# Sharing the copies of turned probability blocks between ScalarE and VectorE: alternate groups in every step

### Which function is being tuned?

```python
scores = jnp.einsum('bqhd,bkhd->bhqk', q, k) / jnp.sqrt(f)
scores = scores + alibi[None]                  # a slope per head, times the distance
scores = jnp.where(causal == 0, -1000000000.0, scores)
weights = jax.nn.softmax(scores, axis=-1)
attn = jnp.einsum('bhqk,bhkd->bqhd', weights, v)
```

### What was edited?

`by_act` gives ScalarE the groups with an even sum of group number and head, in every step, so that head 0 begins with ScalarE and head 1 with VectorE. Before, ScalarE had all groups but the third one and head 1's second one, except in the last two steps, where it had the even groups of both heads. The waits on copies follow from the same function. Per pair, ScalarE copies 40 groups and VectorE 40, where it was 50 and 30.

```diff
     t, h, g = e
     if h == 2:
         return False
-    if t >= NT - 2:
-        return g % 2 == 0
-    return not (g == 2 or (g == 1 and h == 1))
+    return (g + h) % 2 == 0
```

### What did one profiled run look like?

How to read it: one execution, slowest core, us unless ns; L and a number is a source line. 1 busy time by engine, 2 the same in 40 slices (tenths; PEclk the granted TensorE clock), 3 DMA queues, 4 the chain that set the end, 5 groups by cost and what they waited for, 6 DMA issues and landing times. The chain is left out here.

```text
span 2799.3 us, 56722 instructions
## 1 busy us (share of the span) xinstructions
PE 2635.5 (94%) x22246; PEld 2159.3 (77%) x22246; DVE 1844.4 (66%) x4585; ACT 1405.2 (50%) x2601; POOL 758.1 (27%) x769
## 2 busy tenths in 40 slices
PE   5999589999999999999999999999789999999998
PEld 4888467777777777877777777777578888988887
DVE  6888477787787787787787787787552451531722
ACT  2000256566566666666666666666443343343432
POOL 3666514314314404404404404404000000000000
PEclk9999799999999999999999999999899999999999
DMA  4677422022022022022022122111244544544544
GB/s 139 205 207 215 138 83 80 29 84 79 29 92 73 28 92 73 28 92 73 32 87 73 35 85 75 53 65 40 83 163 156 205 151 143 188 166 145 189 149 151
DMA packets 143313, 298.71 MB, mean 107 GB/s; under 512 B 20036, under 2 KB 62788, under 8 KB 134856
## 3 DMA queue, kind: packets, MB, share of 16 engines
q1 hardware_dynamic: 129032, 274.42, 28.3%
q10 hardware_dynamic: 14016, 20.62, 2.7%
HBM read 198.50 MB, written 96.47 MB: 105 GB/s over the span
## 5 line engine op out<-in xcount | busy, mean ns | idle before, releaser
L628 ACT ACTIVATE rows<-rows,row_min 128x256 f32<-128x256 f32 (+14 forms) x480 | 600.4, 1254 | 11.2 <-DVE row_min L684 11.2
L636 ACT ACTIVATE pt<-ps_t 128x512 f32<-128x512 f32 (+3 forms) x800 | 400.7, 536 | 383.8 <-PE ps_t L781 383.2
L804 PE MATMUL ps_v<-pt,v 128*64 128x128 f32 x8704 | 561.3, 277 | 19.5 <-DVE pt L698 19.5
L781 PE MATMUL ps_t<-ident,rows 128*128 128x128 f32 x4320 | 570.6, 280 | 2.8
L804 PEld LDWEIGHTS ps_v<-pt,v 128*64 128x64 f32 x8704 | 469.5, 137 | 122.4 <-issue 70.6
L781 PEld LDWEIGHTS ps_t<-ident,rows 128*128 128x128 f32 x4320 | 465.1, 141 | 86.3 <-issue 63.5
L684 DVE CUSTOM_DVE_ANT_0 rows<-ps_s,bias,row_min 128x512 f32<-128x512 f32 (+3 forms) x768 | 462.2, 647 | 31.0 <-PE ps_s L759 29.7
L698 DVE COPY pt<-ps_t 128x512 f32<-128x512 f32 (+2 forms) x480 | 279.9, 600 | 257.0 <-PE ps_t L781 253.6
L759 PE MATMUL ps_s<-k_hi,q_hi 64*128 64x512 f32 (+2 forms) x1280 | 278.3, 429 | 61.3 <-DVE row_min L684 31.1
L684 DVE CUSTOM_DVE_ANT_0 rows<-ps_s,bias 128x512 f32<-128x512 f32 (+2 forms) x480 | 296.2, 654 | 51.8 <-PE ps_s L759 51.6
L578 POOL TENSOR_SCALAR bias<-rel,slopes 128x512 f32<-128x512 f16 (+1 forms) x160 | 207.8, 1308 | 409.3 <-DVE lo_max L719 390.2
(11 more groups left out here) (110 smaller groups left out, 3915.2 us busy)
## 6 DMA issues: line engine op xcount, KB each, us to landing
slab_hi<-slab_scratch SPq DMA_DIRECT2D x100, 512.0 KB, 3.8
slab_lo<-slab_scratch SPq DMA_DIRECT2D x100, 512.0 KB, 4.7
qk_scratch<-turned_qk SPq DMA_DIRECT2D x256, 64.0 KB, 2.2
qk_scratch<-turned_qk ACTq DMA_DIRECT2D x256, 64.0 KB, 2.4
v_scratch<-v_rows SPq DMA_DIRECT2D x16, 1024.0 KB, 4.6
q_raw<-qk_scratch SPq DMA_DIRECT2D x16, 1024.0 KB, 5.6
k_raw<-qk_scratch SPq DMA_DIRECT2D x16, 1024.0 KB, 7.8
v<-v_scratch SPq DMA_DIRECT2D x16, 1024.0 KB, 10.6
```

What stands on the lines that cost most here:

```text
L628: act.activation(r, r, ACT.Exp, bias=row_min[:, t, head, last:last + 1], scale=-1.0, accum_out=row_sum[:, t, head:head + 1]).then_inc(expe ...
L636: act.activation(pt[:, t % 2, head, k0:k0 + k, :], ps_t[:, bank(e), 0:k * P].rearrange("p (k c) -> p k c", k=k), ACT.Copy).then_inc(out_by ...
L781: last = pe.transpose(ps_t[:, bank(e), j * P:(j + 1) * P], rows_of(t)[:, head, (k0 + j) * P:(k0 + j + 1) * P], ident[:])
L804: last = pe.matmul(ps_v[d, t % 2, :], v[:, u, k, d], pt[:, t % 2, head, k, :], start=k == 0, stop=k == t)
```

### How long did it take before?

| | |
|---|---|
| Time, median of 3 | 2805.88 us (2801.56 to 2811.33) |
| Profiled execution | 2801.12 us, span 2799.3 us |
| TensorE busy | 94% of the span (weight loads 77%) |
| VectorE busy | 66%; 76 to 81% in the attention (400 to 2000 us, by stretches of 100 us) |
| ScalarE busy | 50%; 62 to 66% in the same stretches |
| TensorE's granted clock, mean | 0.984 of full speed |
| Copies by ScalarE (L636) | x800, 400.7 us, mean 536 ns |
| Copies by VectorE (L698) | x480, 279.9 us, mean 600 ns |

### What did the forecast say?

It took TensorE as nearly always busy in the attention. Early copies +1.2 us per pair, less about 0.3 us at the pair's end, gave 0.9 us x 16 pairs, about +14 us: 2820 us, between 2800 and 2842.

### Faster or slower?

Run time stayed within half a per cent, up by 0.21%.

The kernel became a little slower: 2808.13 us (2805.24 to 2814.14) against 2802.26 us (2798.23 to 2811.33), medians of 20 executions each; the ratio is 1.0021, with a 95% interval from 1.0013 to 1.0029, so about 6 us. The profiled execution has a span of 2805.6 us. The lines of the kernel after stand two above those before: L802 is the product with v (before L804), L757 the scores (L759), L779 and L812 the turns of probabilities and reciprocals (L781, L814), L696 and L634 the copies of VectorE and ScalarE (L698, L636).

What follows compares the result with a forecast made beforehand.

Steps and rivals of the forecast that it cites:

- ScalarE's relief wins nothing: Attention: ScalarE is in neither large TensorE wait, so the ten copies it loses per pair win nothing by themselves.
- the copies added in steps 1 to 4: VectorE has no gaps there; half of the 2.35 us of added copies is charged to the path, +1.2 us per pair.
- The idle 0.60 us: VectorE's idle time before its copy at 985.31 us, cited for gaps from step 5 on that take added copies.
- steps 5 to 7 have room: From step 5 on VectorE has gaps for its added copies, so only those of steps 1 to 4 are charged.
- The added work: VectorE's extra copies in steps 0 to 7, at 0.28 to 0.69 us each, about 4.7 us per pair.
- nothing behind gives the loss back: The sum over whole pairs: net 0.9 us times 16 pairs, about +14 us, with no later wait absorbing it.
- its rival: Banks absorb VectorE's early backlog and alternation halves copy waits, 0.6 us per pair; about 2796 us; faster given 0.14.
- steps 8 to 11 are neutral: Middle steps of each pair: the prediction's sum has no term for them.
- the end of a pair wins 0.3 us: Last three steps: ScalarE takes head 1's last group, so the product with v waits about 0.3 us less per pair.

### Why was the prediction wrong: the loss was there, and a wait behind it took most of it back?

**Main cause of the outcome.** The attention goes through 16 pairs of heads, with 16 steps in each; TensorE turns (transposes) blocks of probabilities into a ring of three PSUM banks, and ScalarE or VectorE copies them out, group by group. The forecast was a loss of 14 us; the kernel went from 2802.26 to 2808.13 us, a loss of 6 us. The new division costs the kernel about 25 us by itself: with eight slots in place of four for the finished outputs in both kernels, it took 2794.77 us with the new division and 2769.85 us with the old one. In the kernels as they are only 6 us of this show, because with four slots VectorE, in step 6 of nearly every pair, waits for a store that lies in the DMA queue behind the loads for the next pair. With the old division and with the new, that store landed 42.3 us on average after the event in step 13 of the pair before that sets these loads off. A delay of the early steps, up to the length of the wait, only shortens it: step 6 went from 7.12 to 5.96 us per pair.

**That ScalarE's relief wins nothing: borne out as far as seen.** ScalarE lost 60 us of copies. At the end of a pair, where the product with v waits for the last groups, the wait stayed: 16.6 us for VectorE before, 16.9 us for ScalarE after, in the same 1400 us.

**That the copies added in steps 1 to 4 cost about 1.2 us per pair: right in size, only in part for the reason given.** These steps lost 1.44 us. The prediction had VectorE falling behind with the bias. That wait grew by 0.33 us, in step 3. In step 1, which lost 0.21 us, the product of step 0 waits 0.18 us for VectorE's copy. Most came from the ring of three banks: step 4 lost 0.90 us, 0.68 us of it while TensorE waited for one bank. The reciprocals are turned into the bank of head 0's second group, and VectorE copies that group only behind four pieces of bias, which it ended 2.1 us after TensorE's first turn of the step, where it had been 1.1 us. It takes both: with only step 4 shared as before, the 2.1 us stayed and the step took 4.22 us in place of 5.06; and step 5, with the same order, lost nothing. The copy itself takes 0.28 us. The idle 0.60 us that the prediction read as room from step 5 on lies in step 4, before VectorE's copy of head 1's second group.

**That steps 5 to 7 have room: right.** Steps 5 and 7 kept their times within 0.03 us, and so did step 6 within 0.06 us once its wait for the store was taken out.

**The added work: too small.** The prediction counted 4.7 us per pair more on VectorE; its copies grew by 104 us over 16 pairs, 6.5 us per pair. The sum had left out that VectorE's copies grow in steps 8 to 10 and 12 to 14 too.

**That nothing behind gives the loss back: the step that failed.** The prediction added the early loss to the time of the pair, times 16, for 14 us net. It priced TensorE's wait for the bias, 19.8 us over 1400 us, as one thing; its rival let the backlog be absorbed, but by the banks. Of these 19.8 us, 17.3 were step 6's, where VectorE itself stood idle for a store, 0.9 to 3.3 us in each of the 14 pairs between the first and the last. Two runs show it. With that wait taken out, the loss came through in full (25 us). With it left in and the largest early loss removed (step 4 shared as before), the time hardly fell: step 4 won 0.84 us and step 6 lost 0.80 us, and the ratio to before was 1.0012 (1.0000 to 1.0025), against 1.0021 for the whole change.

**That steps 8 to 11 are neutral, as they were left out of the sum: wrong.** They cost 0.07 to 0.10 us each, 0.36 us per pair, nearly 6 us in all. These do come through, since they lie behind step 6 and ahead of the event in step 13 that starts the next loads. With these four steps shared as before, the kernel took the time of before (2801.42 us, ratio 1.0003, 0.9993 to 1.0012). In step 9, as its timeline shows, TensorE waits for one bank, and VectorE frees it with a copy of 0.69 us where ScalarE took 0.60 us. The Trainium skill, "VectorE: DVE Perf Modes", in its section on the TRN2 errata, gives fixed and per-element cycles for copies from PSUM by either engine; worked out for 512 elements, at one element per cycle, they make an estimate of 0.66 and 0.57 us. The traces differ from that by about 5%, and agree on the difference of 0.09 us.

**That the end of a pair wins 0.3 us: near in size (0.20 us), not for the reason given.** The prediction let the product with v wait less once ScalarE takes head 1's last group. That wait did not shrink (16.6 and 16.9 us over 1400 us), and in step 13, the row it was read from, head 1's last group was ScalarE's already. What was won lies in steps 12 to 14, 0.33 us together, against 0.20 us lost in step 15 and 0.07 us won at the last turn of the pair. In step 12 TensorE no longer waits about 0.2 us for a bank that VectorE empties; the rest was not followed. That the number came near is luck.

Added up from the traces, per pair: +1.44 (steps 1 to 4) - 1.16 (step 6) + 0.36 (steps 8 to 11) - 0.20 (the end) = +0.44 us; with steps 2, 5 and 7 the trace shows +0.42, and over 16 pairs that is about 7 us, where 6 were measured.

The loads and the store stand in one queue, and before the change the store landed 0.2 to 0.4 us after the load of v in each of the 14 pairs between the first and the last. The Trainium skill, "DMA: Bandwidth & Descriptors", section "Two DMAs through the same engine are not ordered", says that descriptors of one queue start in order on an engine, and that a later one may complete before an earlier one has finished writing. The landings here, always in the order of issue, are in keeping with the first and show no case of the second.

### What carries over to other kernels?

Before a delay is added to the end, look for the next wait whose end does not depend on it, such as a DMA behind a large load. A delay that comes after the event which starts that DMA is free up to the length of the wait, and a gain in the same place is worth nothing: here 0.84 us won in step 4 came back as 0.80 us in step 6. Sort a wait's total by step before it is priced; the same two names can stand for two causes. When work moves to another engine, count where it comes to stand in that engine's list, how late that engine is there and which buffer the work holds until then, and only then its duration: here a copy of 0.28 us held TensorE up for 0.68 us.

### What did the runs show of the hardware beyond that?

A 64 KB store that took 1.5 us alone took up to 9.8 us, in the 30 us of the trace shown, behind loads of 1 MB each in the same queue, and in the first pair VectorE stood 10.32 us for one. Eight slots for the outputs in place of four, 2 KB more per partition, took the original kernel from 2801.84 to 2769.85 us, over five times what the change under study moved.
